# A state-space scan with its input product two pairs ahead instead of one

### What does this kernel compute?

```python
delta = jnp.minimum(jax.nn.softplus(dt) + 0.0001, 10.0)
deltaA = jnp.minimum(jnp.exp(delta[..., None] * A[None, None]), 10.0)
deltaB_u = jnp.clip(delta[..., None] * Bmat[:, :, None, :] * xc[..., None], -10.0, 10.0)
...
h = jnp.clip(a_t * h + bu_t, -20.0, 20.0)
...
y = jnp.einsum('bldn,bln->bld', hs, Cmat)
y = jnp.clip(y + xc * D_param, -50.0, 50.0)
y = y * _silu(z_path)
return jnp.einsum('bld,ed->ble', y, W_out)
```

### What was edited?

The product on VectorE runs two pairs in front of the scan. Products and states get a third buffer, in a tile (`probs`) that the scan leaves free there. TensorE spreads delta of a pair beside the input of the pair two further on, and the start of the loop is written out for it. GpSimd's and ScalarE's program are the same but for the buffer index.

```diff
-        NB, NH, NHC = 2, 2, 4
-        bu_ring = [ring[:, i:i + 2, :] for i in (0, 2)]
-        h_ring = [ring[:, i:i + 2, :] for i in (4, 6)]
+        NB, NH, NHC = 3, 3, 4
+        bu_ring = [ring[:, i:i + 2, :] for i in (0, 2)] + [probs[:, 1, 0:2, :]]
+        h_ring = [ring[:, i:i + 2, :] for i in (4, 6)] + [probs[:, 1, 2:4, :]]
...
-            def spread_both(q):
-
+            def spread_delta(q):
                 if q >= 2:
                     pe.wait_ge(h_done, 2 * (q - 1))
-                if q + 1 < Q:
-                    pe.wait_ge(bu_done, q + 1)
                 for i in range(2):
                     spread(decay_bank(2 * q + i), delta, 2 * q + i).then_inc(delta_ps, 1)
-                if q + 1 < Q:
-                    spread_dxc(q + 1)
+
+            def spread_both(q):
+
+                if q + 2 < Q:
+                    pe.wait_ge(bu_done, q + 2)
+                spread_delta(q)
+                if q + 2 < Q:
+                    spread_dxc(q + 2)
...
             spread_dxc(0)
-            spread_both(0)
+            spread_delta(0)
+            pe.wait_ge(bu_done, 1)
+            spread_dxc(1)
+            pe.wait_ge(bu_done, 2)
+            spread_dxc(2)
...
                 scan_input(0)
+                scan_input(1)
                 for q in range(Q):
                     c, i = divmod(q, PAIRS)
-                    if q + 1 < Q:
-                        scan_input(q + 1)
+                    if q + 2 < Q:
+                        scan_input(q + 2)
```

### What does the profiler show before the change?

How to read it: one execution, slowest core, us unless ns; L and a number is a source line. 1 busy time by engine, 2 the same in 40 slices (tenths; PEclk the granted TensorE clock), 3 DMA queues, 4 the chain that set the end, 5 groups by cost and what they waited for, 6 DMA issues and landing times.

```text
span 931.7 us, 16188 instructions
## 1 busy us (share of the span) xinstructions
PE 743.7 (80%) x6000; PEld 289.5 (31%) x6000; DVE 718.5 (77%) x1036; ACT 529.9 (57%) x1206; POOL 338.8 (36%) x330
## 2 busy tenths in 40 slices
PE   2768788899999999999989899994575786677663
PEld 1444333332333233332323545541111221222212
DVE  7777787988888998999840535656999999999970
ACT  2523556766777878888987445552333553553534
POOL 9201221112001102101001401001988998988880
PEclk9855789988998999999988999996667766776755
DMA  4340313002000000000000000000000000000000
GB/s 113 90 114 3 69 32 74 3 2 29 9 2 1 2 2 2 3 2 2 2 2 1 1 0 1 1 0 0 1 1 1 1 11 1 1 11 1 1 12 12
DMA packets 19603, 14.34 MB, mean 15 GB/s; under 512 B 3855, under 2 KB 19396, under 8 KB 19524
## 3 DMA queue, kind: packets, MB, share of 16 engines
q1 hardware_dynamic: 19524, 13.31, 6.2%
HBM read 8.91 MB, written 4.19 MB: 14 GB/s over the span
## 4 chain that ended last, share of the span: by engine, by line
PE 43%; DVE 34%; issue 8%; ACT 7%; POOL 6%; DMA 0%; POOLq 0%; SPq 0%; DVEq 0%; ACTq 0%
DVE maxcol L1420 19%; PE bank L749 10%; PE bank L731 5%; DVE arena_v L1642 5%; PE bank L929 5%; PE bank L712 4%; PE bank L848 3%; DVE arena_v L1587 2%; POOL arena_v L556 2%; PE bank L954 2%; POOL arena_v L537 2%; DVE xn L1313 2%; ACT probs L1184 2%; PE bank L827 2%; PE bank L718 1%
## 5 line engine op out<-in xcount | busy, mean ns | idle before, releaser
L1420 DVE TENSOR_REDUCE maxcol<-bank 128x2 f32<-128x1024 f32 (+3 forms) x320 | 323.2, 1060 | 52.3 <-PE bank L718 29.0
L1184 ACT ACTIVATE probs<-bank 128x512 f32<-128x512 f32 (+3 forms) x640 | 300.1, 535 | 90.1 <-PE bank L731 84.0
L522 POOL TENSOR_SCALAR_AFFINE_SELECT probs<-probs 128x256 f32<-128x256 f32 x128 | 52.3, 408 | 413.0 <-ACT probs L1184 412.9
L749 PE MATMUL bank<-probs,arena_v 128*32 128x256 f32 (+3 forms) x2560 | 192.5, 380 | 0.5 <-POOL probs L522 0.5
L929 PE MATMUL bank<-arena_k,sel 32*128 32x512 f32 x512 | 111.9, 930 | 78.2 <-DVE arena_v L1587 77.7
L1642 DVE TENSOR_TENSOR_SCAN arena_v<-bank,carry,arena_v 128x512 f32<-128x512 f32 x128 | 156.8, 1266 | 4.5 <-POOL arena_v L537 4.5
L1264 ACT ACTIVATE bank<-bank,neg_ag 128x512 f32<-128x512 f32 x128 | 79.4, 659 | 138.9 <-PE bank L929 138.9
L556 POOL TENSOR_TENSOR arena_v<-arena_v,c_rep 128x1024 f32<-128x1024 f32 x64 | 150.5, 2352 | 18.1 <-DVE arena_v L1642 14.2
L712 PE MATMUL bank<-arena_k,arena_q 48*128 48x512 bf16 (+3 forms) x640 | 125.0, 374 | 17.8 <-DVE maxcol L1420 14.5
L731 PE MATMUL bank<-arena_q,arena_k 51*128 51x512 bf16 (+3 forms) x640 | 133.2, 369 | 7.0 <-ACT probs L1184 7.0
L537 POOL TENSOR_SCALAR arena_v<-arena_v 128x1024 f32<-128x1024 f32 x64 | 67.0, 1047 | 89.5 <-DVE arena_v L1587 84.3
(11 more groups left out here) (225 smaller groups left out, 737.6 us busy)
## 6 DMA issues: line engine op xcount, KB each, us to landing
split_parts<-parts SPq DMA_DIRECT2D x8, 384.0 KB, 3.6
arena_q<-split_parts SPq DMA_DIRECT2D x48, 64.0 KB
arena_k<-split_parts SPq DMA_DIRECT2D x48, 64.0 KB
x<-in_L_attn_x SPq DMA_DIRECT2D x4, 256.0 KB, 3.0
arena_q<-maxT SPq DMA_DIRECT2D x64, 3.0 KB
out_x<-x SPq DMA_DIRECT2D x4, 256.0 KB, 2.3
probs<-in_L_ffn_w_fc SPq DMA_DIRECT2D x1, 256.0 KB
probs<-in_L_ffn_w_proj SPq DMA_DIRECT2D x1, 256.0 KB
```

The lines of the kernel that those rows point to most:

```text
L749: ins = mm(pv_ps[32 * n:32 * n + 32, lo:hi], vaug[:, j, 4 * quad + n, :], probs[:, s % 3, n, lo:hi], start=(j == 0 and part == 0), stop=(j ...
L1184: f(probs[:, s_ % 3, n, q0:CW], st_bank[(4 * s_ + n) % 3][:, q0:CW], ACT.Exp, scale=DK ** -0.5).then_inc(exp_done, 1)
L1420: v.tensor_reduce(maxcol[:, w_ % 2, i, 2 * m:2 * m + 2, g], job_banks("piece", gp)[:, :, 0:w], AX.X, ALU.max).then_inc(scores_max, 1)
```

### What were the times without the change?

| what | value |
|---|---|
| time, median of 3 (range) | 928.58 us (928.39 to 934.68) |
| the profiled execution's own time | 933.36 us |
| its span in the profile | 931.7 us |
| scan, first product to last scan | about 644 to 903 us of the span |
| VectorE busy, 706 to 736 us | 29.09 of 30 us |
| GpSimd busy, 706 to 736 us | 27.38 of 30 us |
| TensorE busy, 706 to 736 us | 20.85 of 30 us |

### What happened to the run time?

Slower: a run takes 9.9% more time than it did.

The changed kernel takes 1023.91 us (median of 4, 1020.54 to 1026.46), the kernel before took 931.63 us (median of 4). The ratio is 1.0986, with a 95% interval of 1.0939 to 1.1033. I had forecast 930.0 us.

A forecast was written before the change was run, and what follows sets the result against it. The prediction took VectorE, the fuller engine, in lockstep with GpSimd to bound the scan. With almost no wait returned and a dearer start, 928.6 + 1.4 = 930.0 us, between 927.5 and 932.5 us.

The forecast's parts named there:

- Its spread runs in the same place: TensorE in the scan: the product's input keeps one pair of banks, so its spread stays between one product and the next.
- in the steady part every wait keeps its place: Scan after its start: all waits stay where they were, one pair's number shifted, with almost none of 4.5 us returned.
- strongest way to slower: Scan: the new order leaves a 0.2 us wait for a spread in each of 64 pairs, about 13 us, 942 us; chance 0.03.
- The start: First product to first scan: two products of 1.23 us, each behind its own spread of 1.25 us, 1.4 us later.
- the scans' waits for the clip: VectorE's scans waiting on GpSimd's clip, 4.5 us: almost none returned, since GpSimd's order is unchanged; all removed would give 925 us.

### Why was the prediction wrong?

- **The main cause, which the prediction didn't have.** A spread is a small matmul that lays delta, or delta times x (the input of the product), over the partitions. The kernel places each on one of four 32-row blocks of TensorE. Spreads that are issued together ran side by side here only when they used different blocks. The change issued delta of pair q beside the input of q + 2 in place of q + 1, and pairs alternate between two sets of blocks, so four spreads on four blocks became four on two. Eight matmul records took 3.79 us and not 2.09 us, both at a granted clock of 0.50. Two runs show it. With the changed kernel's lead, order and buffers kept and the input's spread alone moved to the other blocks, the kernel took 937.11 us beside 935.4 us of the kernel before. With the same move in the kernel before, where it makes the blocks collide, it took 1031.45 us in its one run. (The move feeds the scan from other channels, with the same instructions otherwise.) The changed kernel took 1023.91 us.
- **How 1.70 us become 92 us.** The product reads the spread input from a single pair of PSUM banks, so TensorE and VectorE hand it to and fro: spread, product, spread. Before, one such turn needs 2.09 us of spreads and 1.42 us from their end to the next ones, in which the product of 1.23 us lies: 3.51 us (645.70 to 649.21), which hides behind VectorE's own 3.69 us per pair. After, it needs 3.79 us and 1.35 us, 5.14 us, and sets the pace. When the sums over the states run in between, a turn grows to 5.58 us (669.04 to 674.62). Measured, the 63 steps from the first scans to the last took 3.98 us each before (649.07 to 900.09) and 5.39 us each after (653.50 to 993.12), 88.6 us more together; with 3.35 us at the start that is the 91.9 us of the scan. VectorE's wait for the spread went from 5.1 to 106.0 us. That the steps grew by 1.41 us and not by the 1.67 us from 3.69 us to the mean of the two turns fits what the 3.98 us before hold beside the 3.69 us: gates and waits. After, at least one such gate cost hardly anything: the step with it took 5.61 us (921.87 to 927.48).
- **The failed step.** "Its spread runs in the same place" and "in the steady part every wait keeps its place" are true of the order of instructions and of the semaphores. The prediction took from it that each burst of spreads keeps its duration, and put nothing on that term. That step failed: which spreads stand side by side had changed, and with it what they take. The prediction's "strongest way to slower", a wait of 0.2 us per pair, had the right wait, for a spread, and an eighth of its size: the waits come to 106.0 us over 64 pairs, 1.66 us each.
- **It could be read before.** The trace before has the row of the last spread of delta alone, four records of two spreads:

```profile
896.36 2.08 PE L929 MATMUL bank<-arena_k,sel 32*128 32x512 f32 x4
```

Four records took 2.08 us and eight took 2.09 us, at the same granted clock of 0.50. So the eight weren't eight in a row but two sets side by side, and the next question, what lets them, leads to the `tile_position` and the number of the pair.
- **What the Trainium skill says.** The Trainium skill, "TensorE: Matmul & The Clock Gate", Part 3 on packing small matmuls, says that weight loads overlap with matmuls in flight only when their row groups differ, and that matmuls on distinct row groups run concurrently. The trace agrees: eight weight loads in one row of 0.54 us before, four and then two and two with gaps of 0.51 us after, and 2.09 against 3.79 us for the matmuls.
- **The start was mis-sized.** The prediction put 1.4 us on it, with the two spreads of one pair's input at half of the 2.09 us of four. Alone they take 2.08 us. From the first product to the first scan the kernel took 4.65 us before and 8.00 us after, 3.35 us more. With three pairs of lead it was 11.43 us, and that kernel took 941.1 us beside 935.4 us.
- **What held.** The prediction had the scans' waits for the clip, which stands behind other work on GpSimd, stay whatever the lead and the buffers. They did not fall in any kernel that kept its pace: in one trace each they were 4.5 us before, 6.5 us with the lead of two on other blocks, 7.7 us with a lead of three and 8.8 us with the third buffers alone. (In the changed kernel, whose scans came later anyway, they were 1.5 us.) A lead of two without the collision gained nothing that was measured (ratio 1.0011, 0.9984 to 1.0037).
- **The clock has a part in it.** From 712 to 742 us TensorE's granted clock was 0.76 before and 0.50 after; with the blocks set apart again it was 0.75 (PE and the other engines' busy time, then PEclk; before, after, blocks set apart):

```profile
712.00:742.00 30.00, 19.14 (x108) 5.68 (x112) 28.44 (x26) 14.22 (x46) 27.30 (x18) 0.76 0.00 1
...
712.00:742.00 30.00, 27.30 (x72) 7.63 (x72) 20.20 (x17) 7.74 (x17) 21.32 (x14) 0.50 0.00 1
...
712.00:742.00 30.00, 20.40 (x112) 5.93 (x112) 29.04 (x26) 13.37 (x39) 27.30 (x17) 0.75 0.00 0
```

From the first product to the last scan it was 0.69 before and 0.53 after, 0.71 with the blocks set apart and 0.52 with the lead of one on shared blocks: the lower clock came and went with the sharing. A low clock alone does not slow the steady step: the kernel before has steps wholly at 0.50, the 1.2 GHz level, and they take 3.69 us a pair, as at 1.00 (3.70 us, 667.87 to 671.57); the changed one's take 5.14 us and more at 0.50. But at 1.00, the 2.4 GHz level, a step with shared blocks is no longer either. The changed kernel's trace has such a step, at 1.00 from 861.43 to 863.42 us:

```profile
861.43 1.99 PE L929 MATMUL bank<-arena_k,sel 32*128 32x512 f32 x8 [0.36 <-DVE arena_v L1594]
865.13 3.79 PE L929 MATMUL bank<-arena_k,sel 32*128 32x512 f32 x8 [1.71 <-DVE probs L1594]
```

The eight records on two blocks took 1.99 us, the product behind them didn't wait, and the next spreads came 3.70 us later. As far as these steps show, the loss needs both, two sets of spreads on the same blocks and the lower level, and the sharing brought the lower level for most of the scan. Why it did, with TensorE busy for 27.30 of 30 us and not 19.14 us, isn't shown.

### What carries over to other kernels?

When matmuls are packed by row blocks, the blocks are a resource of the schedule, as banks and buffers are: before moving a matmul beside another, write down the block of each, for even and for odd steps. A lead that is even, where the blocks alternate from pair to pair, can make a free spread cost most of its time; here leads of one and three are fine and two is not. And a count of waits that all keep their place says nothing of durations: compare the busy time of a whole burst with that of a part of it (four records in 2.08 us, eight in 2.09 us) to see what runs side by side.

### What did the runs show of the hardware that was not expected?

- Two spreads alone took 2.08 us, four on four row blocks 2.09 us, four on two blocks 3.79 us, all at a granted clock of 0.50. The second set on the same blocks costs 1.71 us, most of its time; on other blocks 0.01 us.
- With four blocks at full clock (1.00 from 667.87 to 669.00 us before) the eight records took 1.14 us; with two blocks at full clock (1.00 from 861.43 to 863.42 us after) 1.99 us.
- The kernels whose spreads share blocks had a mean granted clock of 0.53 and 0.52 over the scan, though TensorE was busy for more of it; those whose spreads don't had 0.69 and 0.71.
- A third buffer for the product, with the lead left at one, made the kernel 0.3% faster (ratio 0.9968, 0.9955 to 0.9980). A VectorE instruction that waits for the one just ahead of it on VectorE starts 0.10 us after its end by the record; without that wait it starts 0.08 us before it. That the product's buffer and not that of the states brings this follows from the waits in the code; the two were not run apart. Its granted clock over the scan was also higher, 0.76 against 0.69, so how much of the 0.3% the missing wait brings isn't shown.
